# One projection for theta and phi, their halves exchanged by DMA, and filler products among the small transforms

## The chip, the cores and the metric

The kernel runs on all 8 NeuronCores of one Trainium2 chip, one image of the batch on each. The metric is the device time of one execution in microseconds (us), which is that of the slowest core. The engines are TensorE (PE, its weight loads PEld), VectorE (DVE), ScalarE (ACT), GpSimd (POOL) and SyncE (SP), which here only issues DMAs.

## The reference

Four layers are applied to an image of 128 channels and 64 x 64 positions. The change touches the first two:

```
# layer 0: attention over the N = 4096 positions
theta = einsum('kc,bcn->bkn', w_theta, xf)      # 64 x 4096
phi   = einsum('kc,bcn->bkn', w_phi, xf)        # 64 x 4096
g     = einsum('kc,bcn->bkn', w_g, xf)          # 64 x 4096
attn  = softmax(einsum('bkn,bkm->bnm', theta, phi), axis=-1)
x     = einsum('ck,bkn->bcn', w_last, einsum('bnm,bkm->bkn', attn, g)) + x
# layer 1: dilated 3x3 convolution, batchnorm, gelu; then
F2  = fft2(feat)                                # 64 channels of 64 x 64
# head attention between channels of F2, a gate, two inverse transforms, + x
# layer 2: 3x3 convolution, up- and downsampling by 12-tap filters, leaky relu
# layer 3: linear attention with layernorms, two 128 x 128 products, gelu
```

## The kernel before, in words

Everything is written out by hand: each engine has its own program in which the order of the work is fixed, and the engines wait for one another only by semaphores. Nothing is scheduled by a planner.

Layer 0 has two parts. `rounds` loops over 8 blocks k of 512 positions. For each it makes phi (L327), theta (L321) and g (L333, four products) from the image `X`. The weights of theta and of phi are each stored twice side by side (`wth2`, `wph2`, 128 columns), so that 128 partitions come out, which hold the same 64 rows twice. That is wanted since a product over 64 partitions uses half of the array: with a copy of both operands in each half, two such products run at once, one on partitions 0 to 63 and one on 64 to 127. Each value is kept as a high part, rounded by ACT (`ThH`, `PhH`), and the rest, a low part (`ThL` by POOL from an fp32 copy in `th32`, `PhL` by DVE out of PSUM).

Between the projections stand `maxpass` products (L358, L359; one of each is called a pass here). A pass gives 128 + 128 rows of scores against 512 columns in two PSUM banks (`psA`), and DVE takes the maxima of the rows (`maximum`, L1075). There is one `psA`, so pass n waits for maximum n - 1 (`a_used`). The 16 passes of the first block of queries must all be through before attention can begin, since its softmax subtracts a bound made of them (`maxima`, then `rows`, L364). A pass for key block k needs the first block of theta and block k of phi.

`batch` starts with four filler products (`keep_warm`, L294, whose result nobody reads) and is then the attention itself, 64 quads of 4 key tiles: scores (L378, L383), exponentials on ACT (L860), values (L409), sums of the exponentials on DVE and POOL, and the passes of the next query blocks.

SP issues every load in one row: a projection weight, image block 0, two more weights, image blocks 1 to 7, `ident`, the two convolution weights `w1` and `w3`, then 25 small tensors (L264), which all count on one semaphore `w_in`. PE waits for it before the first quad. ACT rounds `w3` to `w3H` after block 4 of `rounds` (L815), and POOL makes `w3L` when theta is through (L1476).

Layer 1 begins with `conv1`. `spectra` follows: 64 small products in 5 groups that transpose the rows of the feature map (L469), 68 in 5 groups for the first direction of the transform (L479), 33 for the real part that the gate uses (L485), then five wide products (L491). After each group ACT and DVE copy a half of it out of PSUM; groups alternate between two banks, so group q waits for the copies of group q - 2. When L485 is through, ACT makes `RG` (L900) and only then the copies of L491 (`FF`, L905).

Of the kernel before, what the change touches and what calls it, by code (L numbers as in the profile page):

```python
# [8 lines left out]
CB = 64  # L9
# [9 lines left out]
OUT_AT, BACK_AT, ROW_AT, EXTRA = 3, 6, 7, 1  # L19
TAPS = 9  # L20
# [62 lines left out]
def build(nc, T, out):  # L83
# [3 lines left out]
    with ctx:  # L87
# [12 lines left out]
        wth2, wph2, wg = sb("wth2", [C, 128]), sb("wph2", [C, 128]), sb("wg", [C, CB])  # L100
# [22 lines left out]
        MI, GTm = wth2, wph2  # L123
# [9 lines left out]
        ThH, at = place("ThH", 0, [128, N], f32r)  # L133
        ThL, at = place("ThL", at, [128, N], f32r)
        PhH, at = place("PhH", at, [128, N], f32r)
        PhL, at = place("PhL", at, [128, N], f32r)
# [55 lines left out]
        th32 = E32[:, NE - 2:NE, :]  # L192

        banks = [ctx.enter_context(nc.psum_tensor(f"banks{i}", [128, n * BW], f32)) for i, n in ((0, 1), (1, 1), (2, 1), (3, 2), (5, 1), (6, 1), (7, 1))]
        bank = [t[:, h * BW:(h + 1) * BW] for t, n in zip(banks, (1, 1, 1, 2, 1, 1, 1)) for h in range(n)]
        psA = banks[3]
        psT = (bank[2], bank[3], bank[6], bank[7])
        psTh, psPh, psG, psU, psO = bank[0:2], (bank[2], bank[6]), bank[5], (bank[1], bank[7]), (bank[6], bank[5])
# [4 lines left out]
        proj_in, ident_in, conv_in = sem("proj_in"), sem("ident_in"), sem("conv_in")  # L203
        ups, consts = sem("ups"), sem("consts")
        th_saved, wH_done, wL_done, sqrt_done = sem("th_saved"), sem("wH_done"), sem("wL_done"), sem("sqrt_done")
        th_ready, ph_ready, g_ready = sem("th_ready"), sem("ph_ready"), sem("g_ready")
        thH_done, phH_done, thL_done, phL_done, g_done = [sem(n) for n in ("thH_done", "phH_done", "thL_done", "phL_done", "g_done")]
# [30 lines left out]
        projections = [(wth2, "wth2"), (wph2, "wph2"), (wg, "wg")]  # L238
        convolutions = [(w1, "w1"), (w3, "w3")]
        weights = [(bn, "bn"), (cgp, "cgp"), (wlast, "wlast"), (tauc, "tauc"), (eyecg, "eyecg"), (w2t, "w2t"),  # L240
# [5 lines left out]
        def _(sp):  # L246
# [7 lines left out]
            sp.dma_start(wth2[:, :], T["wth2"]).then_inc(proj_in, 16)  # L254
            image(0)
            sp.dma_start(wph2[:, :], T["wph2"]).then_inc(proj_in, 16)
            sp.dma_start(wg[:, :], T["wg"]).then_inc(proj_in, 16)
            for k in range(1, NB):
                image(k)
            sp.dma_start(ident[:, :], T["ident"]).then_inc(ident_in, 16)  # L260
            for dst, name in convolutions:
                sp.dma_start(dst[whole(name)], T[name]).then_inc(conv_in, 16)
# [27 lines left out]
        def _(pe):  # L290
# [26 lines left out]
            def rounds():  # L317
                def theta(k):
                    if k >= 2:
                        pe.wait_ge(th_saved, k - 1)  # L320
                    pe.matmul(psTh[k % 2], wth2[:, :], X[:, columns(k)], start=True, stop=True).then_inc(th_ready, 1)  # L321

                def phi(k):
                    pe.wait_ge(x_in[k], 16)
                    if k >= 2:
                        pe.wait_ge(phL_done, k - 1)
                    pe.matmul(psPh[k % 2], wph2[:, :], X[:, columns(k)], start=True, stop=True).then_inc(ph_ready, 1)  # L327
# [9 lines left out]
                pe.wait_ge(proj_in, 16 * len(projections))  # L337
                for k in range(NB):
                    phi(k)
                    if k >= 1:  # L340
                        pe.wait_ge(phH_done, k)
                        pe.wait_ge(thH_done, 1)
                        maxpass(2 * k - 2)
                    theta(k)
                    if k >= 1:
                        maxpass(2 * k - 1)
                    gee(k)
# [1233 lines left out]
```

## Time and profile before

| | before |
|---|---|
| median of 3 runs | 646.21 us (644.93 to 646.32) |
| the profiled execution's own time | 645.9 us |
| its span, slowest core (core 5) | 644.1 us |
| spans of the 8 cores | 640.1 to 644.1 us, medians of the dies 641.3 and 642.1 |
| mean granted TensorE clock, by core | 0.978 to 0.985 |
| PE busy | 610.7 us (95%), 4353 instructions |
| DVE busy | 407.0 us (63%) |
| ACT busy | 326.3 us (51%) |
| POOL busy | 254.7 us (40%) |
| chain that ended last | PE 85%, DVE 8%, ACT 4% |

Instants below are microseconds from the start of the span of core 5. `rounds` takes the first 44 us of it, attention from about 47 to 345, `conv1` until 377, `spectra` and what follows it the rest of layer 1 until 442.

### The profile page before, as it was taken

What the parts mean: (1) busy time and instruction counts of PE and PEld (TensorE: products, weight loads), DVE (VectorE), ACT (ScalarE), POOL (GpSimd) and SP (SyncE); (2) the same over time, 40 slices, a digit from 0 to 9 for tenths busy, and PEclk for the clock granted to TensorE, in tenths of its full rate; (3) what the DMA queues carried; (4) which work ended last, traced back from release to release, by engine and by line L of the source; (5) the groups of instructions that cost most, each with busy time, mean ns of one, the idle gap of its engine ahead of it and who ended that gap; (6) DMA issues with size and microseconds to landing.
All of it is one profiled execution on the core that took longest, in us unless ns stands there. A gap on an engine that the chain in (4) does not pass through costs nothing.

```text
span 644.1 us, 11219 instructions; the slowest of 8 cores (640.1 to 644.1 us)
## 1 busy us (share of the span) xinstructions
PE 610.7 (95%) x4353; PEld 399.6 (62%) x4353; DVE 407.0 (63%) x657; ACT 326.3 (51%) x614; POOL 254.7 (40%) x206
## 2 busy tenths in 40 slices
PE   6988999999999999999999988878999999999997
PEld 3445555555555555555455366646999899998852
DVE  2766777777777777777342532558284498676753
ACT  3553555464645556464653336575444556543334
POOL 2235767677776767777785700015000000000000
PEclk9988999999999999999999986999999999999999
DMA  8100000000000000000000000000000000000003
GB/s 220 42 1 1 1 2 1 2 1 1 1 2 2 1 1 2 1 1 1 2 1 0 2 1 2 2 2 0 1 2 1 1 2 1 2 2 1 2 0 132
DMA packets 6429, 7.02 MB, mean 11 GB/s; under 512 B 2534, under 2 KB 4072, under 8 KB 6376
## 3 DMA queue, kind: packets, MB, share of 16 engines
q1 hardware_dynamic: 6376, 6.30, 3.4%
q8 instruction: 35, 0.57, 0.4%
q14 instruction: 18, 0.15, 0.1%
HBM read 4.20 MB, written 2.10 MB: 10 GB/s over the span
## 4 chain that ended last, share of the span: by engine, by line
PE 85%; DVE 8%; ACT 4%; issue 2%; DMA 1%; POOL 0%; SPq 0%; ACTq 0%
PE banks L409 19%; PE banks L378 14%; PE banks L582 7%; PE banks L358 6%; PE banks L456 5%; PE banks L383 5%; PE banks L655 3%; DVE mx L1075 2%; PE banks L327 1%; PE banks L683 1%; PE banks L390 1%; PE banks L648 1%; PE banks L294 1%; PE banks L333 1%; PE banks L479 1%
## 5 line engine op out<-in xcount | busy, mean ns | idle before, releaser
L1461 POOL TENSOR_TENSOR evens<-evens,E 128x512 f32<-128x512 f32 x144 | 184.2, 1279 | 62.5 <-ACT E L860 49.9
L1075 DVE TENSOR_REDUCE mx<-banks 128x2 f32<-128x1024 f32 x128 | 156.8, 1225 | 64.5 <-PE banks L359 64.5
L860 ACT ACTIVATE E<-banks 128x512 f32<-128x512 f32 x256 | 132.5, 604 | 106.8 <-PE banks L383 105.9
L409 PE MATMUL banks<-E,g 128*64 128x512 f32 x512 | 123.8, 605 | 0.0
L409 PEld LDWEIGHTS banks<-E,g 128*64 128x64 f32 x512 | 31.1, 136 | 59.4 <-issue 51.0
L358 PE MATMUL banks<-PhH,ThH 64*128 64x512 f32 x128 | 58.8, 460 | 5.3 <-DVE mx L1075 5.3
L1108 DVE TENSOR_TENSOR banks<-E,banks 128x512 f32<-128x512 f32 x80 | 54.9, 686 | 13.0 <-ACT E L860 12.9
L359 PE MATMUL banks<-PhH,ThH 64*128 64x512 f32 x128 | 59.1, 462 | 0.0
L358 PEld LDWEIGHTS banks<-PhH,ThH 64*128 64x128 f32 x128 | 23.8, 186 | 52.9 <-DVE mx L1075 40.9
L378 PE MATMUL banks<-ThH,PhH 64*128 64x512 f32 x256 | 52.5, 404 | 0.0
L378 PE MATMUL banks<-ThL,PhH 64*128 64x512 f32 x256 | 51.6, 397 | 0.0
L378 PE MATMUL banks<-ThH,PhL 64*128 64x512 f32 x256 | 51.4, 396 | 0.0
L383 PE MATMUL banks<-MR,minus_sb 64*128 64x512 f32 x256 | 51.4, 395 | 0.0
L1229 DVE TENSOR_TENSOR XhS<-banks,XhS 64x384 fp32r<-64x384 f32 (+1 forms) x22 | 18.0, 820 | 28.8 <-ACT XhS L956 28.7
L582 PE MATMUL banks<-PH,w3H_sb 128*128 128x384 f32 (+3 forms) x99 | 35.5, 359 | 0.0
L655 PEld LDWEIGHTS banks<-dnw_sb,Yt 126*126 126x126 f32 x256 | 33.0, 189 | 2.6
L582 PE MATMUL banks<-PH,w3L_sb 128*128 128x384 f32 (+3 forms) x99 | 33.9, 343 | 0.0
L582 PE MATMUL banks<-PL,w3H_sb 128*128 128x384 f32 (+3 forms) x99 | 33.8, 342 | 0.0
L1501 POOL TENSOR_TENSOR X_sb<-X_sb,rtv 64x512 f32<-64x512 f32 x8 | 11.3, 1422 | 56.3 <-ACT rtv L930 56.1
L655 PE MATMUL banks<-dnw_sb,Yt 126*126 126x64 f32 x256 | 31.6, 267 | 0.0
L956 ACT ACTIVATE XhS<-banks 64x384 fp32r<-64x384 f32 (+1 forms) x22 | 18.2, 838 | 24.6 <-PE banks L604 24.6
L456 PE MATMUL banks<-X_sb,w_sb 128*64 128x488 f32 (+3 forms) x144 | 30.6, 567 | 0.0
(242 smaller groups left out, 1077.4 us busy)
## 6 DMA issues: line engine op xcount, KB each, us to landing
X_sb<-x SPq DMA_DIRECT2D x8, 256.0 KB, 6.6
out<-oo SPq DMA_DIRECT2D x8, 256.0 KB, 2.1
w<-w SPq DMA_DIRECT2D x1, 576.0 KB, 7.6
w_sb<-w SPq DMA_DIRECT2D x1, 288.0 KB, 6.4
wkvc_sb<-wkv SPq DMA_DIRECT2D x1, 128.0 KB
wlast_sb<-wlast SPq DMA_DIRECT2D x1, 65.0 KB
wth_sb<-wth SPq DMA_DIRECT2D x1, 64.0 KB, 2.2
wph_sb<-wph SPq DMA_DIRECT2D x1, 64.0 KB, 3.0
```

The source lines that it names most:

```text
L358: pe.matmul(psA[:, 0:BW], ThH[0:CB, at:at + 128], PhH[0:CB, columns(k)], start=True, stop=True)
L359: pe.matmul(psA[:, BW:2 * BW], ThH[CB:128, at + 128:at + 256], PhH[CB:128, columns(k)], start=True, stop=True).then_inc(a_ready, 1)
L378: pe.matmul(psS[(T + h) % NS], ph[rows_, (i + h) * 128:(i + h + 1) * 128], th[rows_, columns(j)], start=p == 0, stop=False)
L383: pe.matmul(psS[(T + h) % NS], minus[rows_, :], MR[rows_, j % 2, :], start=False, stop=True).then_inc(s_ready, 1)
L409: last = pe.matmul(psYH[h * CB:(h + 1) * CB, :], g32[:, i + h, :], E32[:, (T + h) % NE, :], start=i == 0, stop=i == MC - 2)
L456: last = pe.matmul(to[:, y, x], w1[:, t, :], Xi[:, shifted(y, 8 * r + DIL * (ky - 1)), shifted(x, DIL * (kx - 1))], start=n == 0, stop=n = ...
L582: last = pe.matmul(to[:, y, x], wt[:, 3 * ky + kx, :], part[:, shifted(y, CROWS * r + ky), shifted(x, kx)], start=n == 0, stop=n == 3 * TA ...
L655: last = pe.matmul(bank[4 + s][0:UM, c * H:(c + 1) * H], Yt[0:UM, s, c * UM:(c + 1) * UM], dnw[:, :], start=True, stop=True)
L860: act.activation(E32[:, T % NE, :], psS[T % NS], ACT.Exp).then_inc(exp_done, 1)
L1075: v.reduce_max(mx8[:, j % 2, t:t + 2, k], psA[:, :].rearrange("p (t m) -> p t m", t=2), AX.X).then_inc(a_used, 1)
L1108: v.tensor_tensor(psSum[:, :], E32[:, T % NE, :], psSum[:, :], ALU.add).then_inc(vector_sum, 1)
L1461: pool.tensor_tensor(evens[:, :], evens[:, :], E32[:, T % NE, :], ALU.add).then_inc(pool_sum, 1)
```

## The change

Theta and phi become one projection: `wtp` holds the 64 columns of theta and the 64 of phi, and `TPH` is theta over phi. The other arrangement, `PTH` (phi over theta), is filled by two DMAs on SP for each block, one per half, and `PTL` in the same way from the low part `TPL`. The two halves of a pass or a score then read their operands from the two tensors. ACT copies one projection for each block and not two, POOL makes all of the low part, DVE none. The passes of the first query block alternate between `psA` and a second pair of banks, `psB`.

```
-        projections = [(wth2, "wth2"), (wph2, "wph2"), (wg, "wg")]
+            for k in range(NB):
+                sp.wait_ge(tpH_done, k + 1)
+                sp.dma_start(PTH[CB:128, columns(k)].bitcast(f32), TPH[0:CB, columns(k)].bitcast(f32)).then_inc(swapped_high[k], 16)
+                sp.dma_start(PTH[0:CB, columns(k)].bitcast(f32), TPH[CB:128, columns(k)].bitcast(f32)).then_inc(swapped_high[k], 16)
+                if k >= 2:
+                    ... the same for TPL and PTL of block k - 2, after tpL_done
             for dst, name in convolutions:
@@ PE
-                    pe.matmul(psTh[k % 2], wth2[:, :], X[:, columns(k)], start=True, stop=True).then_inc(th_ready, 1)
-                    pe.matmul(psPh[k % 2], wph2[:, :], X[:, columns(k)], start=True, stop=True).then_inc(ph_ready, 1)
+                    pe.matmul(psTP[k % 2], wtp[:, :], X[:, columns(k)], start=True, stop=True).then_inc(tp_ready, 1)
+                theta_phi(0)
+                pe.wait_ge(g_in, 16)
+                gee(0)
+                theta_phi(1)
+                gee(1)
                 for k in range(NB):
+                    pe.wait_ge(swapped_high[k], 32)
+                    maxpass(2 * k)
+                    if k + 2 < NB:
+                        theta_phi(k + 2)
+                    maxpass(2 * k + 1)
+                    if k + 2 < NB:
+                        gee(k + 2)
@@ maxpass: pass n waits for maximum n - 2 while n is under 16
+                to = psB if n < NU and n % 2 == 1 else psA
@@ spectra, after each group of L469 and of L479
+                    keep_warm(bank[4], 2)
@@ ACT
+                for k in (1, 2, 4, 6):
+                    act.dma_start(X[:, columns(k)], x_v[0, :, columns(k)]).then_inc(x_in[k], 16)
```

Image blocks 1, 2, 4 and 6 are issued by ACT. The wait for the small tensors goes from before the first quad to the first `outputs`; the convolution weights and these tensors are issued behind all exchanges. `w3H` is made by ACT behind quad 5, `w3L` by POOL after the first query block. The four fillers before `rows` read `TPH` in place of `w3H`.

On PE, in `rounds` before (banks are PSUM, PhH and ThH the high parts):

```order
L327 MATMUL banks<-X_sb,wph_sb 128x512 [waits phL_done,x_in2]
L358 MATMUL banks<-PhH,ThH 128x512 [waits a_used,thH_done,phH_done]
L359 MATMUL banks<-PhH,ThH 128x512
L321 MATMUL banks<-X_sb,wth_sb 128x512 [waits th_saved]
L358 MATMUL banks<-PhH,ThH 128x512 [waits a_used]
L359 MATMUL banks<-PhH,ThH 128x512
L333 MATMUL banks<-wg_sb,X_sb 128x64 [waits g_done]
```

The same place now:

```order
L374 MATMUL banks<-PTH,TPH 128x512 [waits a_used,swapped_high2]
L375 MATMUL banks<-TPH,PTH 128x512
L340 MATMUL banks<-X_sb,wtp_sb 128x512 [waits tp_saved,x_in4]
L374 MATMUL banks<-PTH,TPH 128x512 [waits a_used]
L375 MATMUL banks<-TPH,PTH 128x512
L346 MATMUL banks<-wg_sb,X_sb 128x64 [waits g_done]
```

One of the two wide projections of a round is gone, the one left is two blocks ahead of the passes, and a wait for the exchange stands before the first pass. On SP, where nothing stood between `ident` and the convolution weights, there is now for each of the 8 blocks, here two of them:

```order
L269 DMA PTH<-TPH 64x512 [waits tpH_done]
L270 DMA PTH<-TPH 64x512
L273 DMA PTL<-TPL 64x512 [waits tpL_done]
L274 DMA PTL<-TPL 64x512
L269 DMA PTH<-TPH 64x512 [waits tpH_done]
L270 DMA PTH<-TPH 64x512
```

So each high exchange has the low exchange of an earlier block before it in SP's row. On PE in `spectra` the groups of L469 and L479 (now L487 and L498) are followed by fillers:

```order
L487 MATMUL banks<-eyecg_sb,Fc 64x68 [waits tr_dve,tr_act,f_done]
L487 MATMUL banks<-eyecg_sb,Fc 64x68 x13
L312 MATMUL banks<-w3H_sb 128x512 x2
L498 MATMUL banks<-hdft_sb,F_67 64x66 [waits ht_dve,ht_act]
L498 MATMUL banks<-hdft_sb,F_67 64x66 x13
L312 MATMUL banks<-w3H_sb 128x512 x2
```

Ten pairs of fillers are added; the small products keep their order.

## Rows read from the trace of the kernel before

**Rows 1.** Timeline of PE, one round: start us, us, engine, line, work [idle before].
```profile
19.89 1.08 PE L327 MATMUL banks<-X_sb,wph_sb 128*128 128x512 f32 x2
20.90 0.49 PE L358 MATMUL banks<-PhH,ThH 64*128 64x512 f32 x1
...
21.32 1.12 PE L321 MATMUL banks<-X_sb,wth_sb 128*128 128x512 f32 x2
22.72 0.50 PE L358 MATMUL banks<-PhH,ThH 64*128 64x512 f32 x1 [0.27 <-DVE mx L1075]
...
23.15 1.10 PE L333 MATMUL banks<-wg_sb,X_sb 128*128 128x64 f32 x8
24.09 1.08 PE L327 MATMUL banks<-X_sb,wph_sb 128*128 128x512 f32 x2
```

**Rows 2.** Chain of waits in `rounds`: start us, us, what.
```profile
12.57 0.43 PE banks L358
...
21.44 1.24 DVE mx L1075
```

**Rows 3.** Groups by form, 12 to 40 us: count, busy us, mean ns, idle before.
```profile
L1075 DVE TENSOR_REDUCE mx<-banks 128x2 f32<-128x1024 f32 x13 | 15.9, 1226 | 10.6 <-PE banks L359 10.6
L1465 POOL TENSOR_TENSOR ThL<-E,ThH 128x512 fp32r<-128x512 f32 x7 | 8.9, 1265 | 26.3 <-ACT E L798 26.3
...
L1060 DVE TENSOR_TENSOR PhL<-banks,PhH 128x512 fp32r<-128x512 f32 x7 | 4.8, 680 | 0.0
L797 ACT ACTIVATE ThH<-banks 128x512 fp32r<-128x512 f32 x7 | 4.2, 598 | 5.8 <-PE banks L321 5.8
...
L806 ACT ACTIVATE g<-banks 128x256 f32<-128x256 f32 x6 | 2.3, 384 | 4.3 <-PE banks L333 4.3
...
L815 ACT ACTIVATE w3H_sb<-w 128x1152 fp32r<-128x1152 f32 x1 | 1.2, 1159 | 0.0
```

**Rows 4.** Timeline of DVE, the last maximum of `rounds`.
```profile
44.09 1.23 DVE L1075 TENSOR_REDUCE mx<-banks 128x2 f32<-128x1024 f32 x1 [0.89 <-PE banks L359]
```

**Rows 5.** DMA issues: count, KB each, median us to landing.
```profile
X_sb<-x SPq DMA_DIRECT2D x8, 256.0 KB, 6.6
...
wth_sb<-wth SPq DMA_DIRECT2D x1, 64.0 KB, 2.2
```

**Rows 6.** Tile `X_sb` on SP, its landing times; timeline of SP, one issue.
```profile
DMA to landing us min/median/max: 4.2/6.6/7.7
...
11.93 0.43 SPq L264 DMA_DIRECT2D w2t_sb<-w2t  x1
```

**Rows 7.** Windows of 1 us: PE busy, granted clock, DMA share, GB/s.
```profile
10.00:11.00 1.00, 1.00 (x6) 1.00 0.96 231
...
380.00:381.00 1.00, 1.00 (x27) 0.78 0.00 0
```

**Rows 8.** Timeline of PE in `spectra`.
```profile
376.99 1.87 PE L469 MATMUL banks<-eyecg_sb,Fc 64*64 64x68 f32 x56
379.98 3.85 PE L469 MATMUL banks<-eyecg_sb,Fc 64*64 64x68 f32 x72 [1.12 <-DVE F L1149]
384.47 7.74 PE L479 MATMUL banks<-hdft_sb,F 64*64 64x66 f32 x136 [0.64 <-DVE F L1149]
393.14 2.08 PE L485 MATMUL banks<-wdft_sb,T 128*4 128x64 f32 x66 [0.93 <-DVE T L1154]
395.15 3.20 PE L491 MATMUL banks<-T,wdft_sb 128*128 128x512 f32 x4
399.39 2.25 PE L491 MATMUL banks<-T,wdft_sb 128*128 128x512 f32 x6 [1.04 <-ACT FF L905]
```

**Rows 9.** Timeline of PE where fillers (L294) stand in the kernel before.
```profile
43.98 2.07 PE L294 MATMUL banks<-w3H_sb 128*128 128x512 f32 x4
...
618.71 0.69 PE L704 MATMUL banks<-kvn 128*65 128x65 f32 x8
619.21 0.71 PE L294 MATMUL banks<-w3H_sb 128*128 128x512 f32 x2
619.77 0.69 PE L704 MATMUL banks<-kvn 128*65 128x65 f32 x8
```

**Rows 10.** Windows, all engines (PE, PEld, DVE, ACT, POOL), then clock, DMA share, GB/s.
```profile
384.00:400.00 16.00, 13.56 (x208) 10.95 (x209) 4.28 (x11) 8.65 (x18) 0.00 (x0) 0.57 0.01 2
...
620.00:624.00 4.00, 4.00 (x29) 2.86 (x28) 1.08 (x6) 0.00 (x0) 0.00 (x0) 1.00 0.00 0
```

More of the change, by code:

```diff
@@ L19 @@
 OUT_AT, BACK_AT, ROW_AT, EXTRA = 3, 6, 7, 1
+WEIGHTS_AT = 5
 TAPS = 9
@@ L131, in place @@
             return nc.alloc_sbuf_tensor_at(name, shape, dt, offset=arena_at + at), at + size
[L133 to L136, printed above, removed]
+        TPH, at = place("TPH", 0, [128, N], f32r)
+        TPL, at = place("TPL", at, [128, N], f32r)
+        PTH, at = place("PTH", at, [128, N], f32r)
+        PTL, at = place("PTL", at, [128, N], f32r)
         MR, at = place("MR", at, [128, 2, BW], f32r)
@@ L190, in build @@
         oo, at = place("oo", at, [128, 2, BW])
[L192 to L196, printed above, removed]
+        tp32 = E32[:, NE - 2:NE, :]
+        ThetaH, PhiH = (TPH, PTH), (PTH, TPH)
+        ThetaL, PhiL = (TPL, PTL), (PTL, TPL)
+        banks = [ctx.enter_context(nc.psum_tensor(f"banks{i}", [128, n * BW], f32)) for i, n in ((0, 1), (1, 1), (2, 1), (3, 2), (5, 1), (6, 2))]
+        bank = [t[:, h * BW:(h + 1) * BW] for t, n in zip(banks, (1, 1, 1, 2, 1, 2)) for h in range(n)]
+        psA, psB = banks[3], banks[5]
         psT = (bank[2], bank[3], bank[6], bank[7])
-        psTh, psPh, psG, psU, psO = bank[0:2], (bank[2], bank[6]), bank[5], (bank[1], bank[7]), (bank[6], bank[5])
+        psTP, psG, psU, psO = bank[0:2], bank[5], (bank[1], bank[7]), (bank[6], bank[5])
         psS, psSum, psYH, psZ, psM = (bank[0], bank[1], bank[2], bank[7]), bank[6], bank[5], (bank[2], bank[7]), bank[2]
@@ L385, in outputs @@
             def outputs(g):
+                if g == 0:
+                    pe.wait_ge(w_in, 16 * len(weights))
                 pe.wait_ge(folded, g + 1)
@@ L747, in batch @@
             def batch():
-                pe.wait_ge(th_saved, NB)
+                pe.wait_ge(tp_saved, NB)
                 pe.wait_ge(g_done, NB)
-                pe.wait_ge(phL_done, NB)
-                pe.wait_ge(wH_done, 1)
-                keep_warm(bank[0], 4)
+                for _ in range(4):
+                    pe.matmul(bank[0][:, :], TPH[:, 0:128], TPH[:, columns(0)], start=True, stop=True)
                 pe.wait_ge(ident_in, 16)
@@ L873, in quad @@
                     exponentials(T)
+                if Q == WEIGHTS_AT:
+                    act.wait_ge(conv_in, 16 * len(convolutions))
+                    act.activation(w3H[:, :, :], w3[:, :, :], ACT.Copy).then_inc(wH_done, 1)
             def layer1():
@@ L1057, in rounds @@
             def rounds():
-                def phi(k):
-                    v.wait_ge(phH_done, k + 1)
-                    v.tensor_tensor(PhL[:, columns(k)], psPh[k % 2], PhH[:, columns(k)].bitcast(f32), ALU.subtract).then_inc(phL_done, 1)
-                for k in range(NB):
-                    if k >= 1:
-                        maximum(2 * k - 2)
-                    phi(k)
-                    if k >= 1:
-                        maximum(2 * k - 1)
-                maximum(NU - 2)
-                maximum(NU - 1)
+                for n in range(NU):
+                    maximum(n)
             def maximum(n):
@@ L1473, in _ @@
             for k in range(NB):
-                theta(k)
-            pool.wait_ge(wH_done, 1)
-            pool.tensor_tensor(w3L[:, :, :], w3[:, :, :], w3H[:, :, :].bitcast(f32), ALU.subtract).then_inc(wL_done, 1)
-            pool.wait_ge(thL_done, NB)
+                theta_phi(k)
+            pool.wait_ge(tpL_done, NB)
             for j in range(NB):
@@ L1483, in _ @@
                 merged(j)
+                if is_first(j):
+                    pool.wait_ge(wH_done, 1)
+                    pool.tensor_tensor(w3L[:, :, :], w3[:, :, :], w3H[:, :, :].bitcast(f32), ALU.subtract).then_inc(wL_done, 1)
             fold(NB - 1)
```

110 lines of the change are left out of this document (49 added, 61 removed).

## The prediction, written before the changed kernel ran

> **What bounds the kernel now.** I read the page's shares first: PE is busy for 95% of the span and 85% of the chain that ended last, so time can be won only where PE has less to do, waits, or runs at its lower clock. Then I read the timeline of PE for the two places that the change touches. In `rounds` one round repeats every 4.20 us: L327 starts at 19.89 and again at 24.09 [rows 1]. In it PE makes phi (1.01 us until the next start), a pass (0.42), theta (1.12), waits 0.27, makes a second pass (0.43) and g (0.94). The chain of waits goes through the maximum of 1.24 us on DVE between the two passes [rows 2], as there is one PSUM pair; theta lies under it. So the round is PE work and one maximum in turn, and DVE, ACT and POOL have slack: two maxima of 1.226 us, a low part of 0.680; 0.598 for each copy on ACT; 1.265 us on POOL [rows 3]. The last maximum of `rounds` ends at 44.09 + 1.23 = 45.32 us [rows 4], and nothing of attention can start before it.
>
> In `spectra` the granted clock falls inside the window 380 to 381 [rows 7] and is 0.57 on average from 384 to 400 [rows 10], though PE is hardly idle: before it fell it had made 56 small products at 1.87 / 56 = 0.033 us and waited 1.12 us; behind it the same kind takes 3.85 / 72 = 0.053 us and the next 7.74 / 136 = 0.057 us [rows 8]. The wide L491 takes 3.20 us for 4 records at the low clock and 2.25 for 6 at the full one.
>
> **Part 1, the rounds.** Removed per round: one wide projection on PE (1.12 us, of which the maximum hid all but nothing), one ACT copy of 0.598, and 0.680 on DVE. Removed from the chain: the wait of a pass for the maximum just before it. The new round on PE is pass 0.43, projection 1.01, pass 0.43, g 0.94 = 2.81 us from rows 1; I take 2.85. DVE needs 2 x 1.24 = 2.48, ACT 0.60 + 0.59 + 0.38 = 1.57, POOL 1.27, SP four issues of about 0.47 (0.43 and a gap) = 1.9 us. None of them reaches 2.85, so PE sets the round.
>
> *The exchange.* This is the new wait, and what stands behind it on PE is everything: pass, next projection, g. Its length L is counted from the first issue on SP to the landing of the second half. The trace shows no transfer inside the chip's local memory. The nearest rows are the load of 64 KB into idle queues, 2.2 us, and the image blocks of 256 KB under full load, 6.6 us in the median and 7.7 at most [rows 5, 6]. Each half has 128 KB, the queues are nearly empty by then, so I go by the first row: 2.4 us for a half, and with the second issue 0.47 later L = 2.9; the bounds are 0.47 + 2.2 = 2.7 and 0.47 + 7.7 = 8.2. From the start of round k to the moment when round k + 2 may start go 0.43 (pass) + 1.01 (projection) + 0.65 (copy on ACT, wake of SP) + L = 2.1 + L = 5.0 us, and two rounds last 5.7. The exchange is hidden by 0.7 us; it shows from L = 3.6.
>
> The two halves of an exchange go out as two DMAs. The Trainium skill ("DMA: Bandwidth & Descriptors", Rules for kernel authors) advises against two transfers to disjoint partition halves: they serialize on the same 16 engines, and one transfer over 128 partitions is better. No run so far shows two such halves; by that rule, and with the 231 GB/s of window 10 to 11 [rows 7], the second half would add about 0.6 us (an estimate), L would be 3.5, still hidden, but with 0.1 us left.
>
> *The start.* The exchange of block 0 stands on the same queue behind image blocks 3, 5 and 7. 2.1 MB of image at the 231 GB/s of rows 7, with the slow first microseconds, are through at about 12.7, the exchange lands at about 13.4 and the first pass starts there; before it was at 12.57 [rows 2]. That is 0.8 us lost. PE is idle for some 2.6 us ahead of it, and part of the first rounds may run at the low clock: 0 to 1.7 us (a wide projection then takes 1.9 instead of 1.1), I take 0.8. That four image blocks are issued by ACT I count at nothing, as the 16 DMA engines are busy for 0.96 of the time [rows 7] whoever issues.
>
> *The end.* Rounds 6 and 7 have no projection; DVE sets them. Round 5 starts at 13.4 + 0.8 + 5 x 2.85 = 28.45; its second pass is done 1.87 us later, at 30.3, and from there the maxima 11 to 15 follow: 5 x 1.24 + 0.2 = 6.4, so the last ends at 36.7 in place of 45.32: 8.6 us less. (Exchange 7 lands at 28.45 + 2.1 + 2.9 = 33.45, when pass 14 gets its banks at 33.0: 0.5 us late, under maximum 13.) PE makes its four fillers under the last maxima and comes to `rows` at a low clock as it did before (four fillers took 2.07 us, 0.52 each [rows 9]).
>
> **Part 2, moved work.** `w3H`, 1.16 us on ACT [rows 3], goes into attention, where ACT is about half idle and the ring of twelve exponential tiles covers POOL's `w3L`. The cover could fail once for ACT, since scores wait for exponentials two tiles back: 0.3 us, bounds 0 and 1.2. The small tensors are issued from about 34 us on, 27 at 0.47 us, and land before 55. The 64 quads take (345 - 47) / 64 = 4.65 us each, so `w3` is wanted past 60 (behind quad 5) and the rest past 90 (quad 11, the first `outputs`). I count nothing. DVE is rid of 8 x 0.68 us, but does not set the round.
>
> **Part 3, the fillers.** Ten pairs. At the full clock a pair among small products takes 619.77 - 619.21 = 0.56 us, at the low one 2.07 / 2 = 1.03 [rows 9]. A group of 28 records is 28 x 0.033 = 0.93 at the full clock, 28 x 0.055 = 1.54 at the low one [rows 8]. With a pair and the full clock a group takes 0.93 + 0.56 = 1.49, hardly less than 1.54. The gain comes where the pair lies under a copy: the first two pairs under the wait of 1.12, the pairs of the two last groups under the waits of 0.64 and 0.93. So L469 until L479 stays within 0.4 us of what it was, and L479 until L485 goes from 393.14 - 384.47 = 8.67 to 4 x 1.49 + 0.80 + 0.93 = 7.7. I count 1.0 us less to the start of L485. L485 itself, 0.0315 us per record at the low clock, is no slower than small products at the full one, 0.033: nothing. L491 at the full clock takes 1.5 and not 3.2, but ACT's `RG` and first `FF` come behind L485 whatever PE does (4.2 us from 395.15 to 399.39), so this is not won: PE is idle for 2.6 us instead of 1.04. Bounds: a gain of 1.4 to a loss of 6.7 (below).
>
> **The sum.** Against the profiled execution's own 645.9 us: -8.6 + 0.3 - 1.0 = -9.3, which is **636.6 us**. The median of the runs shown, 646.21, is 0.3 above that execution. Which core is the slowest depends on when each one's clock falls (640.1 to 644.1 us), so a part of the range is this spread.
>
> **The rivals.**
> - *The clock falls later instead.* With L491 done early PE stands idle for 2.6 us, longer than the 1.12 us ahead of the fall at 380 [rows 7, 8]; against it stands that PE was busy with wide products just before. Then the next three L491 take 1.6 each and not 0.75: 2.5 us. Time 645.9 - 9.3 + 2.5 = 639.1.
> - *The fillers do not hold the clock.* For them speaks window 620 to 624, where pairs of the same fillers among small products have clock 1.00 [rows 9, 10]; against them that L479 at full busy time stayed at the low clock. Then the pairs cost 1.03: two behind L469 in full (2.1), 0.4 for the last of them, four behind L479 (4.1) and 0.1 = 6.7 us. Time 645.9 - 8.6 + 0.3 + 6.7 = 644.3.
> - *The exchange is slower than a round hides.* With L = 5 rounds 2, 4, 6 and 3, 5, 7 start 2.1 + 5 = 7.1 us apart: round 7 starts at 16.25 + 21.3 = 37.55, the end is 3.0 later at 40.6, a gain of 4.8: 645.9 - 4.8 + 0.3 - 1.0 = 640.4.
> - *The exchange makes it slower.* The same mechanism at the loads' worst landing, L = 8.2: round 7 starts at 16.25 + 3 x 10.3 = 47.15, `rounds` ends at 50.15, 4.8 late: 645.9 + 4.8 + 0.3 - 1.0 = 650.0. It decides from L = 6.8. Against it: the image is through by then, and the only heavy queue is gone.
> - *Better than forecast.* Exchange 0 lands with the image, the clock holds at the start, and `spectra` gives 1.4: 634.2.
>
> **How the numbers follow.** Forecast 0.48, later fall 0.20, fillers fail 0.12, slower exchange 0.12, slower than before 0.04, better 0.04. The likeliest is 636.6, its own range 634.5 to 638.5. The range of 8 in 10 takes in the later fall and the slower exchange with the spread of the cores: 633.5 to 643.5. It leaves out most of the failed fillers, the slow case and the best tail. A difference under 0.2%, 1.3 us, can't be told from none. Faster by more: all of forecast, later fall, slower exchange and better (0.84), and 0.07 of the failed fillers (644.3 is below 644.9, the bound): 0.91. The rest of the failed fillers gives 0.03 same and 0.02 slower, the slow exchange 0.01 and 0.03: same 0.04, slower 0.05.
>
> **What would show it.** In the timeline of PE after, round starts 2.85 us apart from about 13.4, with no wait for the exchange before a first pass from round 2 on; DVE's maxima back to back only in the last two rounds; the last maximum ends near 36.7. If a wait before L374 is put down to a PTH DMA in every round, the length L was wrong. In `spectra` the clock is 1.00 through L498, the records there 0.033 us, L485's successor starts 7.7 us after L479's. Clock 0.5 there with pairs of 1.0 us is the failed filler. A window of low clock at the later L491 is the later fall. If attention's period per query block changes by more than a few tenths, the moved work or the operands from two tensors cost something that I set to nothing.

## The result: 651.0 us, slower than before, and not the same on every core

| | before | changed |
|---|---|---|
| median, us | 645.82 | 651.04 |
| lowest execution, us | 644.93 | 650.45 |
| profiled execution, us | 645.9 | 650.81 |
| its spans over the 8 cores, us | 640.1 to 644.1 | 633.1 to 649.0 |
| ratio (95% interval) | | 1.0079 (1.006 to 1.0099) |

The forecast was 636.6, with 633.5 to 643.5 as range. The time missed it by 14.4 us, and on the other side of no change. (Executions in which a whole die ran at a reduced clock from end to end are left out, for both kernels, whereas a core that is slow only in `rounds`, as below, belongs to the kernel and is kept.) In the rows below, line numbers are those of the changed kernel: L340 is the one projection (before L321 and L327), L346 is g (L333), L374 and L375 are a pass (L358, L359), L1081 is the maximum (L1075), L487, L498, L505, L511 and L520 in `spectra` are the former L469, L479, L485, L491 and L500, and L312 is a filler (L294).

The page's shares of the slowest core, and its chain by engine, look as they did before:

```profile
PE 616.5 (95%) x4357; PEld 401.4 (62%) x4357; DVE 401.7 (62%) x649; ACT 321.7 (50%) x606; POOL 254.6 (39%) x206
...
PE 88%; DVE 5%; ACT 4%; issue 2%; DMA 1%; SPq 0%; ACTq 0%
```

PE has eight wide projections less to do, and even with ten pairs of fillers added it is busy for 5.8 us more than the 610.7 before, on a core that takes 4.9 us longer: the first sign that the same products take longer here. The first view to open is then the list of the cores: span and mean granted clock of each.

```profile
core 0: 634.2 us, clock 0.994
core 1: 648.5 us, clock 0.988
core 2: 635.2 us, clock 0.997
core 3: 633.6 us, clock 0.994
core 4: 635.5 us, clock 0.991
core 5: 640.5 us, clock 0.994
core 6: 633.1 us, clock 0.997
core 7: 649.0 us, clock 0.989
```

Five cores do what was forecast: the sum gave a span of 636.6 - 1.8 = 634.8 us, and they have 633.1 to 635.5. Cores 1 and 7 are 14 us longer, core 5 is in between, and the time of the kernel is that of the slowest core. In the two other executions whose times are compared it was core 1 alone (649.5) and core 0 alone (648.7). So 4 of 24 core-executions are over 642 us, and which ones they are changes each time. No core of the kernel before left 639 to 645 us.

The timeline of PE on core 0, one round and the end of `rounds` (start us, us, engine, line, work, idle before):

```profile
8.53 2.05 PE L340 MATMUL banks<-X_sb,wtp_sb 128*128 128x512 f32 x2 [8.53 <-DMA X_sb<-x]
...
11.97 1.21 PE L340 MATMUL banks<-X_sb,wtp_sb 128*128 128x512 f32 x2
...
14.73 0.49 PE L374 MATMUL banks<-PTH,TPH 64*128 64x512 f32 x1 [0.71 <-DMA PTH<-TPH]
...
15.15 1.12 PE L340 MATMUL banks<-X_sb,wtp_sb 128*128 128x512 f32 x2
...
16.63 1.10 PE L346 MATMUL banks<-wg_sb,X_sb 128*128 128x64 f32 x8
...
18.09 1.13 PE L340 MATMUL banks<-X_sb,wtp_sb 128*128 128x512 f32 x2
...
34.80 0.49 PE L374 MATMUL banks<-PTH,TPH 64*128 64x512 f32 x1 [1.32 <-DMA PTH<-TPH]
```

And the same on core 7:

```profile
8.48 2.05 PE L340 MATMUL banks<-X_sb,wtp_sb 128*128 128x512 f32 x2 [8.48 <-DMA X_sb<-x]
...
15.73 0.79 PE L374 MATMUL banks<-PTH,TPH 64*128 64x512 f32 x1
...
16.45 2.07 PE L340 MATMUL banks<-X_sb,wtp_sb 128*128 128x512 f32 x2
...
19.18 1.97 PE L346 MATMUL banks<-wg_sb,X_sb 128*128 128x64 f32 x8
...
21.80 2.07 PE L340 MATMUL banks<-X_sb,wtp_sb 128*128 128x512 f32 x2
...
40.57 1.10 PE L346 MATMUL banks<-wg_sb,X_sb 128*128 128x64 f32 x8
```

Both cores start within 0.05 us of each other and run the same instructions. On core 0 the products reach the pace of the full clock (2.4 GHz) at about 12 us, and a round takes 18.09 - 15.15 = 2.94 us. On core 7 each of them takes close to double, a projection 2.07 us and not 1.12, a pass 0.79 and not 0.49, g 1.97 and not 1.10; the round takes 21.80 - 16.45 = 5.35 us. That is the pace of the low level (1.2 GHz), and it holds from the first product at 8.48 until g at 40.57. PE waits for nothing in between; it has work all the time. Core 1 does the same until 39.25. Core 5 enters the rounds low too and is back at the full pace at 28.52, which is why it has 640.5 us. None of these three cores waited ahead of its first pass; of the five others three did, for 0.22 to 0.71 us, and their clock was up. This is what the windows show (PE busy and number of records, granted clock, DMA share, GB/s), core 7:

```profile
16.00:24.00 8.00, 8.00 (x20) 1.00 0.42 97
```

and core 0:

```profile
16.00:24.00 8.00, 8.00 (x42) 1.00 0.60 138
```

PE is busy for 8.00 of 8 us on both, yet core 7 has 20 records where core 0 has 42. Here is a trap. The granted clock stands at 1.00 in core 7's window as well, though its products go at half the pace. The mean in the list of the cores (0.989) does not contain those 32 us either. At the start of an execution the clock must be read from the duration of one product of a known form, not from the clock column.

On core 7 the work behind `rounds` (L771) starts at 48.24, on core 0 at 36.00; `spectra` starts at 380.62 and 367.42. In `spectra` a second difference appears. Core 0, then core 7:

```profile
367.42 1.05 PE L487 MATMUL banks<-eyecg_sb,Fc 64*64 64x68 f32 x28
368.39 0.73 PE L312 MATMUL banks<-w3H_sb 128*128 128x512 f32 x2
369.06 1.05 PE L487 MATMUL banks<-eyecg_sb,Fc 64*64 64x68 f32 x28
...
383.68 1.16 PE L505 MATMUL banks<-wdft_sb,T 128*4 128x64 f32 x66 [0.28 <-DVE T L1160]
384.77 1.98 PE L511 MATMUL banks<-T,wdft_sb 128*128 128x512 f32 x4
389.00 2.25 PE L511 MATMUL banks<-T,wdft_sb 128*128 128x512 f32 x6 [2.25 <-ACT FF L920]
391.18 2.03 PE L520 MATMUL banks<-w2t_sb,RG 128*64 128x64 f32 x62
```

```profile
402.20 3.85 PE L511 MATMUL banks<-T,wdft_sb 128*128 128x512 f32 x6 [2.25 <-ACT FF L920]
```

The fillers hold the clock in the small products on every core. But behind the wait of 2.25 us for ACT the clock falls on cores 1, 2, 6 and 7: six L511 take 3.64 or 3.85 us there and 2.25 on the others. From the first L487 to L520 it is 23.8 us on four cores and 25.15 or 25.36 on these four; the median over the cores before was 24.1. Core 7 against core 0 is then 13.2 us until `spectra` and 25.36 - 23.76 = 1.6 us in it, together the 14.8 us between their spans.

The exchange itself was near the estimate. The issue groups of the page (KB each, median us to landing) and, below, SP's timeline on core 0 at the last exchange of a high part:

```profile
PTH<-TPH SPq DMA_DIRECT2D x16, 128.0 KB, 2.3
...
X_sb<-x ACTq DMA_DIRECT2D x4, 256.0 KB, 8.2
X_sb<-x SPq DMA_DIRECT2D x4, 256.0 KB, 9.7
```

```profile
31.89 0.46 SPq L269 DMA_DIRECT2D PTH<-TPH  x1
32.39 0.60 SPq L270 DMA_DIRECT2D PTH<-TPH  x1
```

The first half is issued at 31.89, and the pass that wants both starts at 34.80: L = 2.9 us. The exchange of block 5, issued at 25.76, lands at 29.67, after 3.9 us. The image blocks land later than the 6.6 us of [rows 5]; with SP alone as issuer they take 6.4 to 8.2 us in the median of a core (the run with the images on SP, below).

### The profile page after: what moved, and what is told of

Its sections match the earlier page's. It is cut to its first block, busy times and chain, and to the rows that moved or that the text cites. A ratio compares the mean times of both kernels' runs of the same rounds, so it can differ in the third digit from the quotient of the medians.

```text
span 649.0 us, 11233 instructions; the slowest of 8 cores (633.1 to 649.0 us)
## 1 busy us (share of the span) xinstructions
PE 616.5 (95%) x4357; PEld 401.4 (62%) x4357; DVE 401.7 (62%) x649; ACT 321.7 (50%) x606; POOL 254.6 (39%) x206
## 4 chain that ended last, share of the span: by engine, by line
PE 88%; DVE 5%; ACT 4%; issue 2%; DMA 1%; SPq 0%; ACTq 0%
PE banks L427 18%; PE banks L394 14%; PE banks L602 8%; PE banks L374 6%; PE banks L474 5%; PE banks L399 5%; PE banks L675 3%; PE banks L340 2%; PE banks L346 2%; PE banks L312 2%; PE banks L703 1%; PE banks L408 1%; PE banks L668 1%; PE banks L717 1%; PE banks L624 1%
## 5 line engine op out<-in xcount | busy, mean ns | idle before, releaser
L1081 DVE TENSOR_REDUCE mx<-banks 128x2 f32<-128x1024 f32 x128 | 156.5, 1224 | 80.4 <-PE banks L375 80.4
L374 PE MATMUL banks<-PTH,TPH 64*128 64x512 f32 x128 | 61.3, 480 | 3.7 <-DVE mx L1081 2.4
L375 PE MATMUL banks<-TPH,PTH 64*128 64x512 f32 x128 | 61.5, 482 | 0.0
L374 PEld LDWEIGHTS banks<-PTH,TPH 64*128 64x128 f32 x128 | 24.7, 193 | 49.3 <-DVE mx L1081 38.0
L394 PE MATMUL banks<-TPH,PTH 64*128 64x512 f32 x128 | 51.2, 400 | 0.0
L394 PE MATMUL banks<-PTH,TPH 64*128 64x512 f32 x128 | 51.2, 400 | 0.0
L394 PE MATMUL banks<-PTL,TPH 64*128 64x512 f32 x128 | 50.5, 394 | 0.0
L394 PE MATMUL banks<-TPL,PTH 64*128 64x512 f32 x128 | 50.4, 393 | 0.0
L394 PE MATMUL banks<-TPH,PTL 64*128 64x512 f32 x128 | 50.3, 393 | 0.0
L394 PE MATMUL banks<-PTH,TPL 64*128 64x512 f32 x128 | 50.0, 391 | 0.0
```

The costliest lines, as they stand in the source:

```text
L374: pe.matmul(to[:, 0:BW], ThetaH[0][0:CB, at:at + 128], PhiH[0][0:CB, columns(k)], start=True, stop=True)
L375: pe.matmul(to[:, BW:2 * BW], ThetaH[1][CB:128, at + 128:at + 256], PhiH[1][CB:128, columns(k)], start=True, stop=True).then_inc(a_ready, 1)
L394: pe.matmul(psS[(T + h) % NS], phi[h][rows_, (i + h) * 128:(i + h + 1) * 128], theta[h][rows_, columns(j)], start=p == 0, stop=False)
L1081: v.reduce_max(mx8[:, j % 2, t:t + 2, k], of[:, :].rearrange("p (t m) -> p t m", t=2), AX.X).then_inc(a_used, 1)
```

## The experiments

The theory after the result (A): the time is that of a core whose clock does not rise ahead of the rounds, and what PE does before the first pass decides it. The rivals: the exchange is too slow (B), or the pairs of fillers in `spectra` cost it (C). A core-execution is called low here when its span is over 642 us. That is a count for kernels with rounds of 2.94 us; where an experiment makes the rounds longer, it counts too many. A core that is low for a part of the rounds only, as core 5 above, is not counted.

**Fillers ahead of the first projection.** Sixteen wide products of zeros on PE while the image arrives, `for _ in range(16): pe.matmul(bank[0], MR[:, 0, 0:128], MR[:, 0, :])` ahead of `theta_phi(0)`.

> The changed kernel with 16 filler products (of zeros) on PE ahead of the first projection, while PE waits for image block 0 until 6.5 to 8.7 us. Theory A (some cores enter the rounds at TensorE's lower clock and the rounds as they are now, 5.35 us each at it, never raise it until about 40 us): with the clock raised ahead of the first projection no core is left behind, every core's span is 633 to 637 us, the time is 635 to 638. Theory B (those cores are late for another reason, such as the exchange DMAs or an image block that lands late on them): one or more cores stay at 640 to 650 and the time stays at 650.

Measured: 651.62 us, ratio 1.0102 (1.0064 to 1.014); 21 of 40 core-executions low, more than without the fillers. PE on core 5:

```profile
7.86 1.10 PE L340 MATMUL banks<-X_sb,wtp_sb 128*128 128x512 f32 x2 [0.49 <-DMA X_sb<-x]
...
13.73 0.50 PE L377 MATMUL banks<-PTH,TPH 64*128 64x512 f32 x1 [2.19 <-DMA PTH<-TPH]
...
15.21 0.63 PE L377 MATMUL banks<-PTH,TPH 64*128 64x512 f32 x1
...
15.78 1.97 PE L346 MATMUL banks<-wg_sb,X_sb 128*128 128x64 f32 x8
```

The clock was up for the first four product groups. These were done the sooner, PE then waited 2.19 us for exchange 0, and the clock fell 1.5 us behind that wait, in the first round, to stay low until `rounds` ended. So the theory as put on record fell: raising the clock early is not enough. In this execution seven cores of eight fell behind that wait (1.7 to 2.2 us), four of them were back within two rounds, and the one that kept the clock had waited 1.13 us.

**The same without the pairs in `spectra`** (`keep_warm(bank[4], 2)` deleted at both places).

> As the one before (16 fillers ahead of the first projection), but without the ten pairs of fillers in spectra. By the traces of before and after, the stretch from the first L469/L487 to the first L500/L520 took 24.1 us without the pairs and 23.8 with them, or 25.3 on the cores where the clock fell behind the transforms. Theory 'the pairs pay nothing': the time is within 1 us of the kernel with the pairs, faster on the slowest core by up to 1. Theory of the prediction (pairs gain 1.0): 1 us slower.

Measured: 651.74 us, 1.0095 (1.0068 to 1.0122), 16 of 32 low. Much as with them, and half of the core-executions low: C fell, though a difference of a few tenths would not be seen behind the low rounds.

**All image blocks issued by SP**, as before the change; ACT issues none.

> The changed kernel with all image blocks issued by SP in the order 0 to 7, as before the change. Theory 'the second issuing queue delays block 0': its first projection starts at 5.3 to 6 us and not at 6.5 to 8.7, good cores end about 1 us earlier (632 to 634). Rival 'block 0 is late for another reason': no change in the start. For the low clock in the rounds, theory A says that one core or more is still left behind in most runs, time 645 to 650, as the products of the rounds are the same.

Measured: 653.54 us, 1.0112 (1.0083 to 1.0142), 24 of 32 low: the most of all runs. Block 0 comes earlier indeed, so the first projection starts at 4.1 to 5.2 us and not at 6.5 to 8.7. That answers to the rule of the Trainium skill ("DMA: Bandwidth & Descriptors", Rules for kernel authors) that spreading DMAs over the issuing engines gains no bandwidth; here the second issuer made the first block some 3 us later. But exchange 0, issued at 7.89 on core 4 in the midst of the image, lands 8.3 us later at 16.16, where core 0 of the changed kernel had 11.2 and 14.73, and PE waits longer for it. So an exchange can be as slow as the upper bound of 8.2 in the prediction, but only among image blocks. PE on core 4:

```profile
9.23 1.00 PE L346 MATMUL banks<-wg_sb,X_sb 128*128 128x64 f32 x8
16.16 0.79 PE L374 MATMUL banks<-PTH,TPH 64*128 64x512 f32 x1 [5.93 <-DMA PTH<-TPH]
...
16.89 2.07 PE L340 MATMUL banks<-X_sb,wtp_sb 128*128 128x512 f32 x2
```

It had the full clock at 9.23, waited 5.93 us, and came out at the low level.

**A pair of fillers in each round**, behind `gee(k + 2)`.

> The changed kernel with a pair of filler products (128 x 512) at the end of each of the six rounds that have a projection. Theory A1 (what keeps the low clock is that the products of a round are too thin for the clock to rise, so that more of them raise it): no core stays low for more than a round or two, slowest core 638 to 642, all cores 2 to 3 us longer than the good cores of the changed kernel (pair 0.43 to 0.56 us, six times). Rival A2 (only what PE does before the first projection decides): one core or more stays low and becomes slower still, 6 x 0.85 = 5 us over 649, some 653.

Measured: 641.6 to 652.1 us over seven executions, 0.9988 (0.9954 to 1.0022); 5 of 56 core-executions low. The round is 3.46 us at the full clock. In the traced execution two cores entered low and came out of it after between two and four rounds; without the pairs core 5 needed between two and three, cores 1 and 7 between four and five. Neither theory held as it was put: the low clock outlasted a round or two, but the slowest core was at 650.3 us and not at some 653. 5 of 56 against 4 of 24 is too few to say that the pairs help; they cost all cores 0.5 us in each round, and some core was still low in three of the seven executions.

**Fillers ahead of the first projection and ahead of the first pass**: the sixteen, and fourteen more behind `gee(1)`, in the wait for exchange 0.

> The changed kernel with 16 fillers ahead of the first projection and 14 more between the g products of block 1 and the first pass, where PE waits for the exchange of block 0. What the first four runs left as theory A: the clock falls, or stays low, over the wait for that exchange (1 to 6 us of idle PE), and the thin rounds behind it don't raise it. Then with both gaps filled no core stays low: slowest core 635 to 640, time 636 to 641. Rival C (the rounds themselves lose the clock, however they are entered): cores fall in the rounds all the same, time 645 to 652.

Measured: 639.69 us, 0.9906 (0.989 to 0.9921); none of 32 core-executions low, all at 633.9 to 638.3 us. PE on core 0:

```profile
1.88 5.94 PE L352 MATMUL banks<-MR 128*128 128x512 f32 x16 [1.88 <-POOL minus_sb L1479]
7.65 1.02 PE L340 MATMUL banks<-X_sb,wtp_sb 128*128 128x512 f32 x2
...
11.07 3.43 PE L360 MATMUL banks<-MR 128*128 128x512 f32 x14
14.43 0.50 PE L379 MATMUL banks<-PTH,TPH 64*128 64x512 f32 x1
...
14.86 1.12 PE L340 MATMUL banks<-X_sb,wtp_sb 128*128 128x512 f32 x2
```

Nothing of the changed code was undone; thirty products that compute nothing are added, and the kernel is 11.4 us faster than as changed. This is the run on which the explanation rests; the three others with both stretches filled like this (12 or 14 fillers in the wait, below) have no low core either, 0 of 128 core-executions in all.

**The exchanges alone on SP's queue**: image blocks 1 to 7, the norms and `ident` are issued by ACT, so exchange 0 has nothing ahead of it on SP.

> The changed kernel with image blocks 1 to 7, the norms' constants and ident all issued by ACT, so that the exchange of block 0 has only block 0 and two weights ahead of it on SP's queue. Theory 'the exchange is late because it stands behind the image on its queue': it lands 3 to 4 us after its issue and not 6.4, PE's wait before the first pass is under 1 us, fewer cores stay low (time 636 to 650). Rival 'the 16 DMA engines are shared, so the queue does not matter': the first pass stays at 14 to 15 us and the time at 650.

Measured: 639.88, 650.63, 651.60 and 653.53 us, too far apart for a ratio. Of 32 core-executions 5 are low, none in the first of these. The exchange still took 4.7 us (issue 9.81, landing 14.54 on core 0), while the DMA engines are busy for 0.89 of the time and more until 12 us; on three cores PE waits 0.26, 0.74 and 1.14 us, on the others not at all. So the wait is no shorter than in the changed kernel (0.22 to 0.71), and this run says nothing on what a shorter one would do. It shows the low clock without any wait once more: core 1 of the traced execution (639.88) went straight into its first pass and was at the low level for its first two rounds.

**The kernel before, made to wait**: ahead of phi of block 2, PE waits for the last small tensor (9.3 us).

> The kernel before, with PE made to wait in rounds ahead of block 2 until all small tensors have landed (some 8 to 10 us idle), so that it enters the six rounds left at the low clock. Theory A (with two wide projections a round is dense enough to raise the clock, with one it is not): every core is back at the full clock within one or two rounds (4.2 us each), time 645.8 + 9 + 3 = 655 to 660, all cores alike. Rival (rounds entered at the low clock keep it, dense or not): rounds of 7.2 us to the end on some cores, 660 to 675, and cores far apart.

Measured: 661.48 us, 1.0244 (1.0193 to 1.0295), 15.6 us more, of which the wait itself is 9.3. The old rounds do fall to the low level when they are made to wait. PE on core 0, then core 2:

```profile
24.44 2.07 PE L327 MATMUL banks<-X_sb,wph_sb 128*128 128x512 f32 x2 [9.41 <-DMA headm_sb<-headm]
...
27.16 1.46 PE L321 MATMUL banks<-X_sb,wth_sb 128*128 128x512 f32 x2
```

```profile
26.61 2.07 PE L321 MATMUL banks<-X_sb,wth_sb 128*128 128x512 f32 x2
```

Three cores are back at the full clock within one round, two within two, the other three need more, and core 2 is still low at 45 us. So that the two wide projections of a round always raise the clock is refuted. Nor is it shown that the old rounds recover sooner than the new: five of eight cores within two rounds here, four of seven in the new rounds of the first experiment, two of eight with the images on SP. What is left as the protection of the kernel before is its opening, in which all eight cores of its trace reach the full pace before 12.5 us; that is an inference, no run changes the old opening alone.

**Each projection made twice** in the changed kernel (the first result is overwritten by the same one). It gives back on PE the wide product per round that the change had saved; ahead of the first pass there are then four wide products, one more than before the change.

> The changed kernel with each projection made twice (the first result is overwritten by the second), which gives PE back the wide product per round that the change took out. Theory A: no core stays low for more than a round or two; rounds of 3.9 us, every core 8 x 1.0 = 7 to 9 us longer than a good core of the changed kernel, 641 to 645, and the time 643 to 647, under the 651 of the kernel with less work. Rival C (what counts is the new waits, not the products): cores stay low with rounds of 7.2 us, time over 655.

Measured: 644.27 us, 0.9971 (0.9956 to 0.9985), spans of 638.2 to 643.7 us in 40 core-executions. The round is 3.80 us, 0.86 more than on a good core of the changed kernel; yet the kernel is 6.8 us faster than as changed. PE on core 0:

```profile
14.58 1.13 PE L340 MATMUL banks<-X_sb,wtp_sb 128*128 128x512 f32 x2
...
18.38 1.12 PE L340 MATMUL banks<-X_sb,wtp_sb 128*128 128x512 f32 x2
```

On all eight cores of the profiled execution the round of block 0 is already at the full pace (projection 1.12 or 1.13 us). Four of the 40 are over 642 us, by at most 1.7; six rounds longer by 0.86 move every core 5 us up, and the longest of them (core 2 of the traced execution, 643.7) has the full pace in all its rounds. More PE work and less time: neither B nor the exchange's place explains that. The doubled products stand both in the opening and in the rounds, so the run does not say which of the two does it.

**Fillers in the wait behind L511**: seven behind the second one, on top of the thirty.

> The kernel with both gaps of the start filled (16 and 14 fillers), and 7 more fillers behind the second wide product L511, where PE waits 2.25 us for ACT. Theory 'the later fall of the clock comes from that wait': the stretch from the first L487 to the first L520 takes 23.8 us on all cores, where it was 25.3 on four of eight; time 1 us under the 639.7 of the kernel without them. Rival (the fall follows from the small products ahead): still 25.3 on some cores, no gain.

Measured: 638.22 us, 0.9888 (0.987 to 0.9906). PE on core 2:

```profile
388.15 2.19 PE L312 MATMUL banks<-w3H_sb 128*128 128x512 f32 x7
390.97 2.25 PE L516 MATMUL banks<-T,wdft_sb 128*128 128x512 f32 x6 [0.63 <-ACT FF L927]
```

The wait is filled but for 0.63 us, the six products take 2.25 us, and from the first transform (L487 of the changed kernel) to L520 it is 23.75 or 23.76 us on all eight cores: no later fall is left. The gain over the run without them is 1.2 us by the two ratios; their intervals overlap, so it is the stage times that show it, not the total.

**The thirty fillers without the pairs of `spectra`.**

> Both gaps of the start filled (16 and 14), and the ten pairs in spectra left out. It prices the second half of the change by itself. By the stretches of the earlier runs (23.8 or 25.3 us with the pairs, 24.3 to 25.1 without): within 1 us of 639.7. By the prediction's term (a gain of 1.0): 640.7.

Measured: 639.35 us, 0.9911 (0.9894 to 0.9929), against 639.69 with the pairs: no difference that can be told. PE on core 1:

```profile
373.43 4.18 PE L492 MATMUL banks<-eyecg_sb,Fc 64*64 64x68 f32 x72 [1.12 <-DVE F L1158]
378.26 7.74 PE L502 MATMUL banks<-hdft_sb,F 64*64 64x66 f32 x136 [0.64 <-DVE F L1158]
```

The clock falls as in [rows 8], and the 136 products take the same 7.74 us. The pairs hold the clock, and cost in time what the clock gives back.

**Both**: the exchanges alone on SP, sixteen fillers, six in the wait, seven in `spectra`.

> Image blocks 1 to 7 issued by ACT, 16 fillers ahead of the first projection, 6 before the first pass, 7 in the wait of spectra. If the exchange of block 0 lands earlier with nothing of the image ahead of it on its queue, the first pass comes at 12.5 to 13.5 us and the time is 637 to 638.5. If the DMA engines are shared whatever the queue, it lands at 13.5 to 14.5, six fillers leave PE idle for 1 to 2 us and a core stays low now and then: 640 to 650.

Measured: 636.63, 636.87, 636.97 and 648.84 us; ratio of the first three 0.987 (0.9853 to 0.9888). In the fourth core 4 came out low (PE waited 1.69 us between the six fillers and the first pass), and core 0 for a part (2.22 us). Three of the fastest executions of all, but six fillers don't cover the wait on every core.

**The same with twelve in the wait.**

> As the last kernel (image blocks 1 to 7 on ACT, 16 fillers ahead, 7 in the wait of spectra), with 12 fillers instead of 6 before the first pass, since 1.7 and 2.2 us of idle PE were left there on the two cores whose clock fell. Theory (the idle time before the first pass decides): no core stays low in any run, all cores 633 to 637, time 637 to 638. If a core still stays low in one run of six or so, the fillers must be sized to the latest landing, as in the kernel with 14.

Measured: 637.69 to 638.95 us, median 638.0, ratio 0.9882 (0.9865 to 0.99), none of 32 core-executions low (633.0 to 637.1). This and 638.22 (fourteen fillers, images issued by both) beat the kernel before by 7 to 8 us, and can't be told from one another. Twelve don't cover the wait everywhere either: core 0 of the trace still waited 1.58 us ahead of its first pass, and kept its clock. There is no sharp bound in these traces: in the run without pairs one core fell behind 1.27 us and another kept its clock behind 1.99.

## Why the prediction was wrong, point by point

*The step that failed is "The start"*: "part of the first rounds may run at the low clock: 0 to 1.7 us ..., I take 0.8". On most cores that is right: five of the eight traced have the full pace by their first round. On three it is not: on core 5 the low clock lasted for over two rounds, on cores 1 and 7 for more than four of the six that have a projection, at 5.35 - 2.94 = 2.4 us each: `rounds` ended 11.9 us later on core 7 than on core 0. The bound of 1.7 us is less than one such round. It rests on something that the prediction does not state, that products raise the clock in `rounds` as they had in the kernel before. The price of a wide projection at the low clock (1.9 us instead of 1.1) was in hand; it was not applied to all the rounds. And the sum was made for one core, where the time is the worst of eight. With one core in six low, and if the cores were independent, 1 - (5/6)^8 = 0.77 of the executions would have at least one; all three did.

What is shown is that the time is lost at the low clock in `rounds`, and that more products ahead of the first pass give it back. The first pass now comes behind two projections and two g, on some cores with a wait; before, it was behind three projections and one g ([rows 1] has the round that follows). Four runs bear on it. Filling the opening and the wait removes all low cores (639.69). Doing each projection twice leaves none low in its trace (644.27). Filling the opening alone, with a wait of 1.1 to 2.2 us behind it, triples them; the run with the images on SP, where the wait is 2.0 to 5.9 us, has most. Whether in the changed kernel it is the order and number of products in the opening, or the rounds behind it, is not separated: no run doubles the first two projections only. What stays open too: on core 7 as changed PE did not wait at all before the first pass, and its records up to there differ from core 0's in nothing but the pace. Why one core's clock rose at 12 us and the other's did not can't be read from these traces. The Trainium skill ("TensorE: Matmul & The Clock Gate", What's actually happening) says that "the default state is throttled, and activity releases the throttle". Core 0 agrees with it. Core 7 was busy without a gap from 8.48 to 40.5 us and was not released: by its rows, a busy PE is not yet a PE that gets its full clock.

*The same step, image blocks issued by ACT: "I count at nothing".* The first projection starts at 6.5 to 8.7 us over the cores, before at 5.3 to 6.0, and the first pass on core 0 at 14.73, where 13.4 was forecast and 12.57 was before [rows 2]. Mis-sized by 1.3 us. The idle time of "some 2.6 us" ahead of it was 0 to 0.71, since the products ahead of it came later.

*Part 1, the rounds.* The mechanism held on the cores at the full clock: a round is 2.94 us, forecast 2.85 (two passes 0.42 and 0.42, projection 1.06, g 1.04). The last maximum ends on core 0 at 33.16 + 4.62 = 37.78 (four of them back to back), forecast 36.7; before 45.32 [rows 4]:

```profile
33.16 4.62 DVE L1081 TENSOR_REDUCE mx<-banks 128x2 f32<-128x1024 f32 x4 [0.23 <-PE banks L375]
```

That is 7.5 us saved of the 8.6. But 45.32 is core 5, the latest of the kernel before; its median core ended at 43.9, and the five good cores end at 37.8 in the median, 6.1 us earlier. That their spans meet the forecast of 634.8 is in part luck: from `rows` to the first transform core 5 had taken 331.1 us, core 0 now takes 329.2, and these 2 us, which nobody forecast, stand in for what the rounds and `spectra` fell short. The exchange was L = 2.9 us at the end, as forecast, and 3.9 for block 5, and showed as a wait of 0.17 and 1.32 us where 0.7 of slack and 0.5 under a maximum were expected; the wait of 1.32 lies under maxima that have no gap between them. The term is right within a microsecond. The two halves land 2.2 and 2.3 us from issue in the median. The rule of the Trainium skill on two halves ("DMA: Bandwidth & Descriptors", Rules for kernel authors) gave 3.5 in the prediction; the measured values lie on both sides of it, and no run here has one transfer in place of the two.

*Part 2, moved work.* Forecast +0.3. From the start of `rows` to the first transform it is 330.0 us before and 329.4 after, as medians over the cores: the cover held.

*Part 3, the fillers in `spectra`.* The clock is 1.00 there, so the mechanism is right. The gain of 1.0 us to L485's start was not there: from the first transform to it 16.15 us before on core 5 and 383.68 - 367.42 = 16.26 after on core 0; against the median core before, 15.7, it is a loss of 0.6. A group of 28 with a pair takes 369.06 - 367.42 = 1.64 us where 1.49 was reckoned: the pair costs 0.67 us and not 0.56, the group 0.97 and not 0.93. Over eight such groups these 0.15 make 1.2 us, about the gain that was missing. In return L505 took 1.16 us at the full clock where the prediction counted nothing for it (2.08 before). And the rival of the later fall, which had 0.20, came true on four cores of eight, at 1.4 or 1.6 us where 2.5 was given; where the slowest core sets the time, it strikes that core as often as not.

*The rivals.* The one on the side of slower was the exchange at 8.2 us, 650.0. The time came close to it, but the mechanism is another. That the clock might fail to rise at all in `rounds` was not among the rivals, though the low clock at the start, and an idle PE ahead of it, stood in the text.

## What to carry to other kernels

Before work is taken off PE near the start of a kernel, ask what the products there do for the clock: here 0.86 us of wide products per round were saved and 14 us lost on a core that stayed at 1.2 GHz until 40 us. A few wide products of zeros, placed in the waits ahead of the steady loop, made most of the gain real (638 us). Covering the first wait and not the second made it worse, and what was left uncovered in front of the first pass was harmless at 1.58 us on one core and too long at 1.27 on a core of another run. Look at all cores and several executions, since what befalls one core in six decides the time of nearly every execution.

## What the hardware showed beyond that

- Products at the low level while PE is busy without a gap, for 32 us (core 7), on single cores, with the granted clock given as 1.00 in those windows; the pace of a product (projection 2.07 against 1.12 us) is the measure there.
- Products of zeros can raise and hold the clock: 16 of them take 5.94 us, the projection behind them is at 1.02 us.
- A transfer of 128 KB between partitions of the chip's local memory takes 2.2 to 2.3 us in the median from issue to landing, with two of them 0.5 us apart; an exchange of two takes 3.5 to 8.3 us while the image arrives (11.23 to 14.73 as changed, 9.81 to 14.54 with the image on ACT, 7.89 to 16.16 with it on SP).
